# Max chunks in two pairs of PSUM banks, and VectorE's maxima ahead of its additions, in a transformer block on one core

### What is the reference?

```python
q_hk = (hidden_q @ Wq.T).reshape(b, s, H, K)
q_big = jnp.einsum('bshk,hkq->bshq', q_hk, w_kc_q)
kv_rope = kv_c * cos[None] + _rotate_half(kv_c) * sin[None]
q_r = jnp.einsum('bshq,hqr->bhsr', q_big, W_qr)
k_r = jnp.einsum('bld,hdr->bhlr', kv_rope, W_kr)
scores = jnp.einsum('bhsr,bhlr->bhsl', q_r, k_r)
attn = jax.nn.softmax(scores, axis=-1)
ctx_c = jnp.einsum('bhsl,bld->bhsd', attn, kv_rope)
ctx_lat = jnp.einsum('bhsd,hkd->bshk', ctx_c, w_kc_kv)
out = ctx_lat.reshape(b, s, H * K) @ Wo.T
```

### Which lines change?

The first 11 rounds use banks 6 and 7 and banks 3 and 4 in turn, with a buffer `above` for each pair, and the other late jobs have three banks instead of five; the list `late` is rearranged so that the first chunk of a round comes ahead of the second chunk of the round before. VectorE signals each half of a round (`s_mrd` counts to 2 for a round), and a first chunk waits for each of its two banks separately. In the loop, VectorE takes the maxima of a slot ahead of its addition of probabilities, the query projection of slot 4 is split in two halves, one ahead of the first chunk and one behind it, and ScalarE takes the part above zero ahead of the exponential in the last slot.

```diff
--- before.py
+++ after.py
@@ -103,7 +103,7 @@
         accP = big[:, 14336:15360]
         nctx = big[:, 15360:15872]
         est = big[:, 15872:16384]
-        above = part(16896, 16896 + NW, a=2)
+        above = (part(16896, 16896 + NW, a=2), part(15360, 15360 + NW, a=2))
         bvo_sb = part(18432, 18944, a=2)
         corr = big[:, 24064:24576]
         rank = part(24576, 24576 + TT * E, a=TT)
@@ -172,9 +172,9 @@
         early = """LN1.0 LE1.0 D.0 LT1.0 LT1.1 D.1 LN1.1 D.2 LE1.1 D.3 QK.0 QK.1 QK.2 QK.3 LT1.2 V.0 LT1.3 S.0 V.1 S.1
                    QK.4 QK.5 N.0 T.0 QK.6 N.1 T.1 C.0 QK.7 C.1 V.2 O.0 S.2 O.1 N.2 S.3 V.3 N.3 T.2 E.0 D.4 T.3 C.2
                    K.0 E.1 C.3 D.5 K.1 O.2 D.6 KS.0 O.3 LN2.0 D.7 E.2 KS.1 E.3 A.0 LE2.0 A.1 D.8"""
-        late = """D.9 LN2.1 D.10 LT2.0 LT2.1 LE2.1 A.2 QP.0 E.4 A.3 D.11 M.0 D.12 M.1 QP.1 E.5 M.2 D.13 M.3 A.4 M.4 E.6 M.5 A.5
-                  M.6 D.14 M.7 LT2.2 M.8 D.15 M.9 LT2.3 M.10 E.7 M.11 KD.0 M.12 A.6 M.13 KD.1 M.14 A.7 M.15 KD.2 M.16 KD.3 M.17
-                  W.0 M.18 MT.0 W.1 M.19 W.2 M.20 MR.0 W.3 M.21"""
+        late = """D.9 LN2.1 D.10 LT2.0 LT2.1 LE2.1 A.2 QP.0 E.4 A.3 D.11 M.0 D.12 M.2 QP.1 M.1 E.5 M.4 D.13 M.3 A.4 M.6 E.6 M.5 A.5
+                  M.8 D.14 M.7 LT2.2 M.10 D.15 M.9 LT2.3 M.12 E.7 M.11 A.6 M.14 KD.0 M.13 A.7 M.16 M.15 KD.1 M.18 KD.2 M.17 MT.0
+                  KD.3 M.20 W.0 M.19 MR.0 W.1 M.21 W.2 W.3"""
         early, late = ([(a, int(b)) for a, b in (w.split(".") for w in text.split())] for text in (early, late))
         jobs = early + late
         OTHER = ("LN1", "LN2", "LE1", "LE2", "QP", "M", "MT", "MR", "N")
@@ -185,7 +185,7 @@
         count = {"act": 0, "dve": 0}
         for i, j in enumerate(bank_jobs):
 
-            bank_of[j] = i % 8 if j in early else i % 5
+            bank_of[j] = i % 8 if j in early else i % 3
             filled[j], before[j] = i + 1, user.get(bank_of[j])
             user[bank_of[j]] = j
             if j in early:
@@ -282,6 +282,17 @@
             r = SLOTS * g + slot + AHEAD
             return r if r < ROUNDS * G else None
 
+        def beside(r):
+            return r % 2 if r < AHEAD else 0
+
+        def max_bank(r):
+            return 3 if beside(r) else 6
+
+        chunk_order = [i for kind, i in jobs if kind == "M"]
+
+        def chunk_count(r, second):
+            return 1 + (chunk_order.index(2 * r + second) if r < AHEAD else 2 * r + second)
+
         def slot_of(k):
             return k if k < 4 else k + 1
 
@@ -428,6 +439,8 @@
                     evacuated(pe, user[bank])
                     evacuated(pe, user[bank + 1])
                     evacuated(pe, ("KD", 3))
+                    if n == 1:
+                        pe.wait_ge(s_mrd, 2 * (AHEAD - 1))
                 if kt == 0 and g % UNITS == 0 and g:
                     pe.wait_ge(s_klo, 4 * b)
                 at = slice(kt * P, kt * P + m)
@@ -459,18 +472,19 @@
                               probs[0:m, n % 4, r * 512:r * 512 + 512], start=kt == 0, stop=kt == KT - 1)
                 last.then_inc(s_pv, 1)
 
-            def project_queries(g):
+            def project_queries(g, t):
                 b, u = g // UNITS, g % UNITS
-                misc_free(pe, ("QP", g))
-                if g == 0:
+                if t == 0:
+                    misc_free(pe, ("QP", g))
+                if g == 0 and t == 0:
                     evacuated(pe, ("LT2", 1))
                     for bank in range(5, 8):
                         evacuated(pe, early_user[bank])
-                for t in range(2):
-                    for k in range(KD):
-                        last = mm(ps[:, 5, t * S:(t + 1) * S], A_sb[:, k, u * 256 + t * P:u * 256 + (t + 1) * P],
-                                  hT[:, k, b * S:(b + 1) * S], start=k == 0, stop=k == KD - 1)
-                last.then_inc(s_qp, 1)
+                for k in range(KD):
+                    last = mm(ps[:, 5, t * S:(t + 1) * S], A_sb[:, k, u * 256 + t * P:u * 256 + (t + 1) * P],
+                              hT[:, k, b * S:(b + 1) * S], start=k == 0, stop=k == KD - 1)
+                if t == 1:
+                    last.then_inc(s_qp, 1)
 
             def max_chunk(r, keys):
                 g, i = divmod(r, ROUNDS)
@@ -482,19 +496,23 @@
                             evacuated(pe, ("KS", 1))
                         elif g % UNITS == 0:
                             pe.wait_ge(s_kgap, 2 * b)
-                    if r:
-                        pe.wait_ge(s_mrd, r)
+                    if r == 1:
+                        for bank in (3, 4):
+                            evacuated(pe, early_user[bank])
                 else:
                     pe.wait_ge(s_above, r + 1)
                 at = slice(part * CW, part * CW + CW)
+                earlier = r - 1 if r >= AHEAD else r - 2
                 for half in range(2):
+                    if keys is kgap and earlier >= 0:
+                        pe.wait_ge(s_mrd, 2 * earlier + half + 1)
                     rows = slice(64 * half, 64 * half + 64)
-                    last = mm(ps[:, 6 + half, 0:CW], qhi[rows, g % 3, t * P:(t + 1) * P], keys[rows, b % 2, at],
+                    last = mm(ps[:, max_bank(r) + half, 0:CW], qhi[rows, g % 3, t * P:(t + 1) * P], keys[rows, b % 2, at],
                               start=True, stop=True)
                 last.then_inc(s_mch, 1)
 
             def transpose_max(g):
-                pe.wait_ge(s_mrd, ROUNDS * (g + 1))
+                pe.wait_ge(s_mrd, 2 * ROUNDS * (g + 1))
                 misc_free(pe, ("MT", g))
                 nc.tensor.transpose(ps[0:QT, 5, 0:P], mxs[:, g % 2, 1, :], ident[:, :]).then_inc(s_mt, 1)
 
@@ -523,7 +541,8 @@
                 j = (kind, i)
                 if kind == "QP":
                     evacuated(pe, ("A", 2 * i + 1))
-                    project_queries(i)
+                    project_queries(i, 0)
+                    project_queries(i, 1)
                 elif kind == "M":
                     max_chunk(i // 2, khi if i % 2 else kgap)
                 elif kind == "MT":
@@ -640,10 +659,12 @@
                 for k in range(GROUPS):
                     if k == 4:
                         r = round_in(g, 4)
+                        if g + 2 < G:
+                            project_queries(g + 2, 0)
                         if r is not None:
                             max_chunk(r, kgap)
                         if g + 2 < G:
-                            project_queries(g + 2)
+                            project_queries(g + 2, 1)
                         if r is not None:
                             max_chunk(r, khi)
                     r = round_in(g, slot_of(k))
@@ -849,10 +870,11 @@
                 acts(qhi[:, g % 3, :], ps[:, 5, :], ACT.Copy).then_inc(s_qhi, 1)
 
             def above_zero(r):
-                act.wait_ge(s_mch, 2 * r + 1)
-                if r:
-                    act.wait_ge(s_mrd, r)
-                acts(above[:, :, :], ps[:, 6:8, 0:CW], ACT.Relu).then_inc(s_above, 1)
+                act.wait_ge(s_mch, chunk_count(r, 0))
+                earlier = r - 1 if r >= AHEAD else r - 2
+                if earlier >= 0:
+                    act.wait_ge(s_mrd, 2 * earlier + 2)
+                acts(above[beside(r)][:, :, :], ps[:, max_bank(r):max_bank(r) + 2, 0:CW], ACT.Relu).then_inc(s_above, 1)
 
             def key_high(b, i):
                 act.wait_ge(s_ktr, 8 * (b - 1) + i + 1)
@@ -945,8 +967,10 @@
                             query_high(g + 2)
                     r = round_in(g, slot_of(k))
                     first, *rest = tiles_of(k)
+                    if k == HEAD and r is not None:
+                        above_zero(r)
                     exponentials(g, first)
-                    if r is not None:
+                    if k < HEAD and r is not None:
                         above_zero(r)
                     for kt in rest:
                         exponentials(g, kt)
@@ -1197,18 +1221,17 @@
             def larger_of_pairs(r):
                 g, i = divmod(r, ROUNDS)
                 t, part = divmod(i, 2)
-                dve.wait_ge(s_mch, 2 * r + 2)
+                dve.wait_ge(s_mch, chunk_count(r, 1))
                 if r:
-                    dve.wait_ge(s_mrd, r)
+                    dve.wait_ge(s_mrd, 2 * r)
                 if i == 0 and g >= 2:
                     dve.wait_ge(s_mt, g - 1)
                 for half in range(2):
                     q = half * (QT // 2) + t
                     before = mxs[:, g % 2, 0, q:q + 1] if part else -3.0e38
-                    ins = V.tensor_tensor_reduce(out=above[:, half, :], in0=ps[:, 6 + half, 0:CW], in1=above[:, half, :], scale=1.0,
-                                                 scalar=before, op0=ALU.add, op1=ALU.max,
-                                                 accum_out=mxs[:, g % 2, part, q:q + 1])
-                ins.then_inc(s_mrd, 1)
+                    a = above[beside(r)][:, half, :]
```

(6 more changed lines are left out.)

### What did one profiled run look like?

One profiled execution on the slowest core, in us unless ns is written; L12 is line 12 of the kernel. 1 busy time (PEld: TensorE's weight loads), 2 busy tenths in 40 slices (PEclk: granted clock), 3 DMA queues, 4 the chain that ended last, 5 costly groups with the idle time before them and its releaser, 6 DMA issues.

```text
span 933.6 us, 13495 instructions
## 1 busy us (share of the span) xinstructions
PE 879.1 (94%) x4816; PEld 531.9 (57%) x4816; DVE 526.6 (56%) x1047; ACT 487.2 (52%) x646; POOL 320.3 (34%) x163
## 2 busy tenths in 40 slices
PE   6999888999999999999999999999999999999997
PEld 3676444445444444444444444444877777777786
DVE  3455446766666766667666666655455444444444
ACT  3335555666666666666666667656054333333332
POOL 0400037533457632466433443356012112121210
PEclk9999789999999999999999999999999999999999
DMA  9220000000000000000000000000111111111111
GB/s 286 98 91 1 1 20 5 1 1 1 2 19 1 1 1 1 19 1 1 1 1 1 1 1 1 1 1 1 40 40 40 60 39 55 43 41 58 39 39 45
DMA packets 8884, 25.74 MB, mean 28 GB/s; under 512 B 1440, under 2 KB 1952, under 8 KB 8736
## 3 DMA queue, kind: packets, MB, share of 16 engines
q1 hardware_dynamic: 8832, 25.06, 8.2%
HBM read 23.87 MB, written 1.05 MB: 27 GB/s over the span
## 4 chain that ended last, share of the span: by engine, by line
PE 88%; DVE 5%; issue 3%; ACT 2%; DMA 1%; SPq 0%; DVEq 0%; ACTq 0%
PE ps L458 19%; PE ps L437 16%; PE ps L713 14%; PE ps L492 10%; PE ps L737 8%; PE ps L471 3%; DVE big L1208 3%; PE ps L681 3%; PE ps L725 2%; PE ps L596 2%; PE ps L506 1%; PE ps L417 1%; ACT big L855 1%; PE ps L550 1%; PE ps L605 1%
## 5 line engine op out<-in xcount | busy, mean ns | idle before, releaser
L843 ACT ACTIVATE big<-ps 128x1024 f32<-128x1024 f32 (+1 forms) x208 | 212.2, 1024 | 122.0 <-PE ps L437 95.5
L458 PE MATMUL ps<-big,kvn 128*64 128x512 f32 (+1 forms) x832 | 203.1, 606 | 0.0
L1110 POOL TENSOR_TENSOR big<-big 128x1024 f32<-128x1024 f32 x64 | 158.6, 2478 | 116.1 <-ACT big L843 115.9
L437 PE MATMUL ps<-arr 64*128 64x512 f32 (+1 forms) x1248 | 173.3, 404 | 0.0
L492 PE MATMUL ps<-arr 64*128 64x418 f32 x512 | 115.3, 444 | 35.5 <-DVE mxs L1208 27.8
L713 PE MATMUL ps<-arr 128*128 128x512 f32 x600 | 146.2, 392 | 0.3 <-issue 0.2
L1233 DVE TENSOR_TENSOR big<-big 128x1024 f32<-128x1024 f32 (+1 forms) x80 | 119.6, 1496 | 41.0 <-ACT big L843 40.9
L492 PEld LDWEIGHTS ps<-arr 64*128 64x128 f32 x512 | 49.6, 187 | 161.3 <-issue 59.6
L1208 DVE CUSTOM_DVE_ANT_0 big<-ps,big,mxs 128x418 f32<-128x418 f32 x128 | 78.4, 650 | 103.5 <-PE ps L492 103.5
L855 ACT ACTIVATE big<-ps 128x836 f32<-128x836 f32 x128 | 110.7, 865 | 41.8 <-PE ps L492 40.3
L437 PEld LDWEIGHTS ps<-arr 64*128 64x128 f32 (+1 forms) x1248 | 113.7, 184 | 31.3 <-issue 5.1
(11 more groups left out here) (146 smaller groups left out, 812.6 us busy)
## 6 DMA issues: line engine op xcount, KB each, us to landing
big<-in_ffw SPq DMA_DIRECT2D x25, 448.0 KB, 3.2
big<-in_wq SPq DMA_DIRECT2D x4, 512.0 KB, 14.8
big<-in_wo SPq DMA_DIRECT2D x4, 512.0 KB, 5.4
kraw<-in_ctxk SPq DMA_DIRECT2D x4, 416.0 KB, 3.2
big<-in_wkcq SPq DMA_DIRECT2D x4, 384.0 KB, 14.0
x_sb<-in_x SPq DMA_DIRECT2D x2, 512.0 KB, 7.4
arr<-mrow SPq DMA_DIRECT2D x64, 2.0 KB
out<-x_sb SPq DMA_DIRECT2D x4, 256.0 KB, 2.2
```

The lines of the kernel that those rows point to most:

```text
L437: last = mm(ps[0:m, bank + half, :], w[rows, b % 2, at], q[rows, g % 3, :], start=kt < 2 and w is dhi and q is qhi, stop=kt >= 2 and q is ...
L458: last = mm(ps[64 * r:64 * r + 64, 4, :], kvn[0:m, (g // UNITS) % 2, kt, 0, :], probs[0:m, n % 4, r * 512:r * 512 + 512], start=kt == 0, s ...
L843: acts(probs[0:m, n % 4, :].rearrange("p (h q) -> p h q", h=2), ps[0:m, bank:bank + 2, :], ACT.Exp).then_inc(s_exp, 1)
L1110: nc.gpsimd.tensor_tensor(accP, accP, probs[:, n % 4, :], ALU.add).then_inc(s_addP, 1)
```

### What were the times without the change?

| | us |
|---|---|
| median of 3 runs | 938.66 |
| lowest and highest | 934.05, 940.58 |
| the profiled execution, its time | 935.39 |
| the profiled execution, its span | 933.6 |
| TensorE busy (share of the span) | 879.1 (94%) |
| VectorE busy | 526.6 (56%) |
| ScalarE busy | 487.2 (52%) |
| GpSimd busy | 320.3 (34%) |
| TensorE on the chain that ended last | 88% |

### What was expected?

The prediction took TensorE to set the pace in the attention loop. From 938.7 us it took off 18 us in the loop and 7 us ahead of it, giving about 914 us, range 903 to 927.

### Did it help?

New time over old: 1.0135, so slower.

| | before | after |
|---|---|---|
| median, us | 937.70 (4 runs) | 950.41 (4 runs) |
| lowest and highest | 934.05, 940.58 | 947.70, 951.96 |
| span of the profiled execution, us | 933.6 | 945.9 |
| VectorE busy, us | 526.6 | 558.7 |

The ratio is 1.0135, with a 95% interval of 1.0089 to 1.018: slower by 1.35%, where about 2.6% faster was forecast.

What follows compares the result with a forecast made beforehand.

Steps and rivals of the forecast that it cites:

- TensorE sets the pace in the loop, and short waits are its only slack: Attention loop: TensorE busy 32.26 of 34.00 us; idle in short max-chunk waits, 24.1 us for maxima, 4.8 us for relu.
- The later additions release buffers later, but VectorE is busy only two thirds of the time: Loop: VectorE's postponed additions release probability buffers later, set against VectorE being busy only two thirds of the time; no cost given.
- The rival at 942 us: Loop: late buffers and relus cost 1.5 us in 16 groups, early stage starved; chances 0.07 within 1%, 0.03 slower.
- The maxima first, so that the wait of 1.21 us in slot 4 goes: Loop, slot 4: maxima before VectorE's 1.67 us addition, and half a projection before the chunk, remove its 1.21 us wait.
- 18 us gained in the loop: Loop: of 28.9 us of TensorE waits for maxima and relu, 18 us counted as gained.
- Its relu, now ahead of its exponential: Loop, last slot: the relu ahead of its exponential frees about 0.4 us in each group.
- 24.1 us of waits for maxima: Loop: TensorE's max chunks wait for VectorE's maxima in 25 waits of about 1 us each, over 550 us.
- The 4 us set aside for a relu behind a half projection: Loop: a 1.0 us half projection is short for the relu, giving back some 0.3 us in 14 groups, 4 us.
- 7 us gained ahead of the loop: Ahead of the loop: a second bank pair removes most waits and some slow clock, 7 us, less three banks' cost elsewhere.
- The 1.72 us for the row of maxima: Ahead of the loop: a wait of 1.72 us for the row of maxima, listed among the waits there.

### Why was the prediction wrong?

The main cause of the outcome is VectorE's new order in one slot of seven: the maxima ahead of the addition of slot 1. It releases the probability buffer of the first exponential of slot 2 late. With the addition put first again in that slot alone, the kernel took 928.13 us instead of 950.41 (0.9951 of the time before, 0.9921 to 0.9981, against 1.0135, 1.0089 to 1.018), as fast as with the old order in all slots (928.4 us). So the new order costs about 22 us by the medians (17 to 20 by the ratios), and the rest of the change gives back only about 7. The new order alone, in the kernel before, took 957.7 us. Two waits of TensorE in each group carry it: a max chunk waits 0.74 us, in the group shown, for ScalarE's relu (the part above zero), which stands behind the late exponential (12.5 us in 16 waits), and the query projection waits 0.57 us for VectorE's scaling of the sums, which must be read out of the bank first (7.3 us in 13 waits), together 19.8 us. Both were gone in the run with slot 1 put back, but for one wait of 1.0 us.

The second wait needs GpSimd as well. The late exponential makes GpSimd's addition of the next tile late, VectorE's addition beside it takes 2.75 us instead of 1.22 us alone, and the scaling stands behind it in the program's order. With GpSimd's additions cut to 64 of 1024 columns the changed kernel took 925.78 us and the kernel before 931.41 (0.9912 and 0.9964, intervals that just touch), so there the change is a small gain; the sums lack most of the odd tiles in both. So the loss is there only while both hold, late release and GpSimd's additions; with either taken away the changed kernel is below the kernel before. Their costs don't add: without contention the late release still cost 11.8 us of waits for the relu, but the two orders took about the same time (925.78 us, and 923.32 with the old order, the intervals of the ratios overlapping); the likely reason is that earlier maxima gave that back. That last balance is read from sums of busy and idle time, and was not isolated further.

Point by point:

- **TensorE sets the pace in the loop, and short waits are its only slack.** Borne out: the two new waits, 19.8 us in pieces of at most 1.5 us, are about what the new order cost.
- **The later additions release buffers later, but VectorE is busy only two thirds of the time.** This is the step that failed. A busy share says nothing of one release. The maxima of a slot start after the last chunk of that slot, so they lie in the next one; an addition behind them ends 2.5 us into it (306.47 to 309.00), while the exponential that needs the buffer starts 0.97 us into it where nothing holds it up (scores at 298.43 and exponential at 299.40 with the addition first in slot 1), so it came 1.6 us late. The prediction put this at nothing and looked at no single buffer. The rival at 942 us named late release at 1.5 us in each of 16 groups, 24 us, which is near the 22 us measured; the result lies above 942 us because the gains were smaller. The rest of the rival did not come: the scores did not wait for exponentials, and the first sums were not late.
- **The maxima first, so that the wait of 1.21 us in slot 4 goes.** In the kernel before a chunk of slot 4 starts 1.21 us late, and the prediction put that down to an addition of 1.67 us that VectorE ran ahead of its maxima. This was a misreading. The addition, at 309.05, ended at 310.72, and the maxima behind it did not wait for it but for their own chunk, as these rows of the kernel before show:

```profile
310.83 0.46 PE L492 MATMUL ps<-arr 64*128 64x418 f32 x2
...
311.33 0.59 DVE L1208 CUSTOM_DVE_ANT_0 big<-ps,big 128x418 f32<-128x418 f32 x1 [0.61 <-PE ps L492]
```

  So taking the maxima first could gain nothing there, and with the new order alone in the kernel before, TensorE's waits for maxima came to 28.5 us after 24.1. The other half of the remedy, half a projection ahead of the chunk (with a wait for each bank by itself), gained it: from the second chunk of slot 3 to the scores of slot 4 TensorE takes 3.41 us with VectorE's old order in all slots (305.04 to 308.45) and 3.40 us with the maxima first in that slot (306.09 to 309.49, slot 1 alone put back).
- **18 us gained in the loop.** With VectorE's old order and the rest of the change the kernel took 928.4 us, 0.9922 of before (0.9893 to 0.9952), about 7 us less, and the loop, from the first group's sums to the last's, was 8.6 us shorter (488.1 against 496.7). The gain in slot 4 came about as reckoned: in one group the stretch from the second chunk of slot 3 to the scores of slot 4 fell from 4.27 to 3.41 us. But part of it was lost again behind the last slot. Its relu, now ahead of its exponential, was to free 0.4 us; instead, in the groups read at 250 us, the exponential starts 2.40 us behind its scores (252.13 after 249.73) instead of 1.03 us (257.41 after 256.38), because the relu has to wait for its chunk first. VectorE's addition of the last tile waits longer (33.1 us of idle time before it, 13.2 before), and with the addition first the maxima behind it are late: up to the scores two slots later TensorE takes 8.30 us instead of 7.45. This was read from the traces and not tested by a run of its own. And of 24.1 us of waits for maxima, a good part did not go but moved between the two matmuls of a chunk, where it counts as busy: the chunks hold TensorE for 126.7 us, busy and idle, against 131.7. The 4 us set aside for a relu behind a half projection were not needed: one wait for a relu was left, of 1.0 us.
- **7 us gained ahead of the loop.** Too much: the sums of the first group came 1.6 us earlier in the changed kernel and 3.3 us earlier with the old order. The waits of 0.4 to 0.7 us ahead of a chunk became pairs of matmuls that take about 1.0 us instead of 0.46, and the granted clock between 90 and 125 us was 0.85, against 0.83 before. The 1.72 us for the row of maxima did go, but in the changed kernel the scores of the loop's first tile start at 122.68 instead of 120.41, behind a wait of 0.90 us for the last folded weights (L957), which the new list puts at its end. The matmul that had waited for that row starts at 123.45, after 123.02 before. The 1.6 us come behind it, where the granted clock from 120 to 140 us is 1.00 instead of 0.83.

The row that shows the 2.75 us isn't a slower addition but a wait inside it: in every overlap from 280 to 600 us in both traces where GpSimd had started first, VectorE's addition ended 1.07 to 1.12 us after GpSimd's (315.32 after 314.24; and before the change 310.72 after 309.63; likewise 305.65 after 304.58 with slot 1 put back), while it takes 1.22 us alone. The Trainium skill says in "SBUF — State Buffer", section "Who interferes with whom", that a VectorE instruction with two inputs in SBUF contends with a GpSimd instruction that reads SBUF. The same section calls the pair of ports that they share an exclusive lock, and says that the order of issue decides who blocks. The ends in these traces agree with that.

### What carries over to other kernels?

Before moving an instruction behind another on one engine, list what each releases and find the consumer in the order of the program, slot by slot: the price is the tightest release, here one buffer in one slot, and a low busy share doesn't bound it. And look at what the instruction that is to come earlier waited for: here the maxima had waited for their chunk, not for the addition ahead of them. If two engines add into rings side by side, ask also what a delay puts next to what: an exponential 1.6 us late pushed GpSimd's addition back, and VectorE's beside it from 1.95 to 2.75 us. And where a wait is split in two, add the busy time of the pair to its idle time before calling the wait gone.

### What was not expected of the hardware?

- VectorE's addition of 128x1024 floats from SBUF takes 1.22 us alone and up to 2.76 us in the changed kernel beside GpSimd's of 2.38 us, ending about 1.08 us after it in nearly all overlaps read. It works the other way too: in the kernel before, a GpSimd addition that starts at 306.82, while VectorE's runs to 307.38, took 2.81 us instead of 2.38. The maxima, which read one operand from PSUM, kept their 0.59 and 0.65 us beside GpSimd's additions.
- Two matmuls on 64 rows each take 0.46 us together as a pair; in the loop of the changed kernel, where the second waits for its own bank, a pair took up to 1.03 us, and the profile counts that as busy.
